# Causal masks of the max pass written in the maxima's own TensorE tile

### Which function is being tuned?

```python
def _L1_attn_ref(x, w_qkv):                 # x: (4, 1024, 128), 16 heads of width 8
    qkv = x @ w_qkv
    q, k, v = jnp.split(qkv, 3, axis=2)     # each to (B, H, T, D)
    att = jnp.einsum('bhqd,bhkd->bhqk', q, k) * scale
    causal = jnp.tril(jnp.ones((T, T), dtype=bool))
    att = jnp.where(causal, att, -jnp.inf)
    att = jax.nn.softmax(att, axis=-1)
    out = jnp.einsum('bhqk,bhkd->bhqd', att, v)
    return out.transpose(0, 2, 1, 3).reshape(B, T, C)

x = x + _layernorm(_L1_attn_ref(_layernorm(x), L1_attn_w_qkv))
```

### Which lines change?

The mask of a diagonal block (128 queries by 128 keys) was added by two matmuls a head, one for each half of the queries, each in a 64x64 quadrant of the array with an identity of 64 rows as weights and 128 mask columns moving; four quadrants served the two heads. Now each head's two matmuls stay on that head's own 64 array rows and all 128 columns of the array, the tile of its maxima. The weights are `pick_bf[rows, half, :]`, an identity of 64 placed at the columns of one half of the queries, zero for the other half. For the first half all 128 keys are written (the triangle, then the constant -1e30); for the second only the last 64 keys. The two heads now alternate from one matmul to the next. `make_masks` builds the new constants with more, smaller steps.

```diff
--- before.py
+++ after.py
@@ -145,6 +145,7 @@
         identity = sb("identity", [P, P])
         ident_bf = sb("ident_bf", [P, P], BF16)
         causal_bf = sb("causal_bf", [P, 2, P], BF16)
+        pick_bf = sb("pick_bf", [P, 2, P], BF16)
         zero_f = sb("zero_f", [P, P])
         causal_row = sb("causal_row", [P, CH])
         minus_half = sb("minus_half", [P, CT])
@@ -252,17 +253,23 @@
             nc.gpsimd.affine_select(out=zero_f[:, :], in_=zero_f[:, :], compare_op=ALU.is_ge, fill=NEG,
                                     base=0, pattern=[[-1, P]], channel_multiplier=1).then_inc(c_const, 1)
             pool.wait_ge(c_const, 4)
-            nc.gpsimd.tensor_copy(causal_bf[:, 0, :], zero_f[:, :]).then_inc(c_const, 1)
-            nc.gpsimd.memset(causal_bf[:, 1, :], 0.0).then_inc(c_const, 1)
             nc.gpsimd.memset(causal_row[:, 0:CH - P], 0.0).then_inc(c_const, 1)
             nc.gpsimd.tensor_copy(causal_row[:, CH - P:CH], zero_f[:, :]).then_inc(c_const, 1)
+            nc.gpsimd.memset(causal_bf[:, 0, :], NEG).then_inc(c_const, 1)
+            nc.gpsimd.memset(pick_bf.rearrange("p h q -> p (h q)"), 0.0).then_inc(c_const, 1)
             pool.wait_ge(c_const, 8)
-            nc.gpsimd.tensor_copy(causal_bf[0:64, 1, 64:128], zero_f[0:64, 0:64]).then_inc(c_const, 1)
+            nc.gpsimd.tensor_copy(causal_bf[0:64, 0, 0:64], zero_f[0:64, 0:64]).then_inc(c_const, 1)
             pool.wait_ge(c_const, 9)
-            nc.gpsimd.tensor_copy(causal_bf[64:128, 1, 0:64], zero_f[64:128, 64:128]).then_inc(c_const, 1)
+            nc.gpsimd.tensor_copy(causal_bf[64:128, 0, 0:64], zero_f[64:128, 64:128]).then_inc(c_const, 1)
             pool.wait_ge(c_const, 10)
-            nc.gpsimd.memset(causal_bf[64:128, 1, 64:128], NEG).then_inc(c_const, 1)
-            pool.wait_ge(c_const, 11)
+            for half in range(2):
+                for pr in range(2):
+                    rows = slice(64 * pr, 64 * pr + 64)
+                    nc.gpsimd.tensor_copy(pick_bf[rows, half, 64 * half:64 * half + 64], identity[rows, rows])\
+                        .then_inc(c_const, 1)
+                    pool.wait_ge(c_const, 11 + 2 * half + pr)
+            nc.gpsimd.tensor_copy(causal_bf[:, 1, 64:128], causal_bf[:, 0, 0:64]).then_inc(c_const, 1)
+            pool.wait_ge(c_const, 15)
 
         def fold(pe):
 
@@ -967,16 +974,13 @@
                                                       skip_group_check=True)
                         for q, k0, nk, o_ in segs:
                             if k0 + nk - 1 == q and not latent:
-                                for pr in range(2):
-                                    for half in range(2):
-                                        to = slice(64 * half, 64 * half + 64)
-                                        at = half if pr == 0 else 1 - half
-                                        rows = slice(64 * at, 64 * at + 64)
-                                        mm = nc.tensor.matmul(ps[to, bank[pr], (o_ + nk - 1) * P:(o_ + nk) * P],
-                                                              ident_bf[rows, rows], causal_bf[rows, pr, :],
-                                                              start=False, stop=True,
-                                                              tile_position=(64 * at, 64 * half),
-                                                              skip_group_check=True)
+                                for half in range(2):
+                                    keys_at = slice((o_ + nk - 1) * P + 64 * half, (o_ + nk) * P)
+                                    for pr in range(2):
+                                        rows = slice(64 * pr, 64 * pr + 64)
+                                        mm = nc.tensor.matmul(ps[:, bank[pr], keys_at], pick_bf[rows, half, :],
+                                                              causal_bf[rows, half, 64 * half:P],
+                                                              start=False, stop=half == 1, skip_group_check=True)
                         mm.then_inc(s_m, 1)
 
                     def value_row(n, i, g):
```

### What does the profiler show before the change?

How to read it: one execution, slowest core, us unless ns; L and a number is a source line. 1 busy time by engine, 2 the same in 40 slices (tenths; PEclk the granted TensorE clock), 3 DMA queues, 4 the chain that set the end, 5 groups by cost and what they waited for, 6 DMA issues and landing times. The chain is left out here.

```text
span 1896.0 us, 37330 instructions
## 1 busy us (share of the span) xinstructions
PE 1637.7 (86%) x12310; PEld 679.1 (36%) x12310; DVE 1312.5 (69%) x3162; ACT 1142.0 (60%) x1788; POOL 662.3 (35%) x1229
## 2 busy tenths in 40 slices
PE   5878788597899999999999888987699999999787
PEld 3321221243343333333333565544333333333233
DVE  6687888676677777777773246665598888889164
ACT  6699998543055555555556433333447777777755
POOL 6464655676222232322322001102412232232373
PEclk9799999799889999999999999898899999999997
DMA  8632334257322221313210410000612222222201
GB/s 239 135 68 55 64 65 126 56 126 169 69 45 52 57 64 41 79 43 67 53 42 24 144 45 1 0 0 22 204 28 44 49 49 49 50 49 65 49 26 45
DMA packets 91797, 125.90 MB, mean 66 GB/s; under 512 B 24501, under 2 KB 63797, under 8 KB 91398
## 3 DMA queue, kind: packets, MB, share of 16 engines
q1 hardware_dynamic: 89526, 121.17, 28.0%
q10 hardware_dynamic: 2096, 2.47, 0.5%
HBM read 75.90 MB, written 47.58 MB: 65 GB/s over the span
## 5 line engine op out<-in xcount | busy, mean ns | idle before, releaser
L1064 ACT ACTIVATE q_buf<-ps 128x1024 f32<-128x1024 f32 (+1 forms) x1152 | 864.1, 822 | 408.0 <-PE ps L939 401.2
L1129 POOL TENSOR_SCALAR_AFFINE_SELECT q_buf<-q_buf 128x256 f32<-128x256 f32 x768 | 364.7, 499 | 731.6 <-ACT q_buf L1064 601.0
L1186 DVE TENSOR_REDUCE o_sb<-ps 128x2 f32<-128x1024 f32 (+1 forms) x544 | 503.6, 969 | 103.0 <-PE ps L963 70.4
L997 PE MATMUL ps<-q_buf,v_buf 128*9 128x512 f32 (+7 forms) x4608 | 462.1, 496 | 58.7 <-POOL q_buf L1129 53.9
L939 PE MATMUL ps<-q_buf,k_buf 49*128 49x512 f32 (+3 forms) x1536 | 311.7, 506 | 0.0
L939 PE MATMUL ps<-q_buf 48*128 48x512 bf16 (+7 forms) x1536 | 260.1, 331 | 33.9 <-ACT q_buf L1064 27.0
L1174 DVE CUSTOM_DVE_ANT_0 pr_buf<-ps,causal_row 128x384 f32<-128x384 f32 (+3 forms) x512 | 223.4, 488 | 85.1 <-PE ps L963 82.4
L1246 DVE TENSOR_SCALAR q_buf<-q_buf 128x1024 f32<-128x1024 f32 x288 | 218.0, 765 | 57.4 <-ACT q_buf L1064 53.0
L997 PEld LDWEIGHTS ps<-q_buf,v_buf 128*9 128x9 f32 (+1 forms) x4608 | 94.0, 95 | 247.5 <-issue 135.0
L939 PEld LDWEIGHTS ps<-q_buf,k_buf 49*128 49x128 f32 x1536 | 133.8, 187 | 129.6 <-issue 54.5
L939 PEld LDWEIGHTS ps<-q_buf 48*128 48x128 bf16 (+1 forms) x1536 | 75.4, 94 | 282.2 <-ACT q_buf L1064 225.0
(11 more groups left out here) (187 smaller groups left out, 1648.8 us busy)
## 6 DMA issues: line engine op xcount, KB each, us to landing
q_buf<-qm_d SPq DMA_DIRECT2D x32, 384.0 KB, 6.9
qm_d<-pr_buf SPq DMA_DIRECT2D x80, 128.0 KB, 2.4
o_d<-pr_buf SPq DMA_DIRECT2D x16, 512.0 KB, 2.7
q_buf<-o_d SPq DMA_DIRECT2D x8, 1024.0 KB, 5.1
q_d<-q_buf SPq DMA_DIRECT2D x48, 128.0 KB, 2.1
k_d<-q_buf SPq DMA_DIRECT2D x48, 128.0 KB, 1.9
k_buf<-km_d SPq DMA_DIRECT2D x32, 192.0 KB, 6.7
q_buf<-q_d SPq DMA_DIRECT2D x60, 96.0 KB
```

The source lines that it names most:

```text
L997: mm = nc.tensor.matmul(ps[VW * j:VW * j + V_ROWS_OUT, o_bank + half % O_BUFS, lo * P:(lo + nq) * P], v, units(i, r, j)[:, 0, off * P:(off ...
L1064: nc.scalar.activation(units(i, g, WIDE * e, WIDE), ps[:, bank:bank + WIDE, :], ACT.Exp, scale=scale).then_inc(s_e, 1)
L1129: nc.gpsimd.affine_select(out=blk, in_=blk, compare_op=ALU.is_ge, fill=0.0, base=0, pattern=[[0, 2], [1, P]], channel_multiplier=-1)\
L1186: nc.vector.tensor_reduce(to, sc, AX_X, ALU.max).then_inc(s_mr, 1)
```

### How long did it take before?

| | before |
|---|---|
| median of 3 runs | 1894.47 us (1889.12 to 1911.62) |
| profiled execution | 1897.73 us, span 1896.0 us |
| TensorE matmuls, busy | 1637.7 us (86%), 12310 instructions |
| VectorE, busy | 1312.5 us (69%) |
| ScalarE, busy | 1142.0 us (60%) |
| the mask matmuls (L975) | 1024, from 1368.3 to 1760.0 us of the span |
| 1420 to 1700 us: TensorE, VectorE, ScalarE, GpSimd busy | 263.7, 245.1, 218.1, 80.6 us; granted clock 1.00 |

### What was expected?

The prediction took VectorE as nearest to the bound in the last 8-wide attention, waiting for masks. Four pairs x 0.15 us x 16 items save 10 us, giving a forecast of 1885 us, range 1872 to 1897 us.

### Faster or slower?

New time over old: 0.9952, so close to no change.

| | before | after |
|---|---|---|
| median of 20 runs each | 1894.31 us (1888.93 to 1918.79) | 1888.26 us (1881.3 to 1893.7) |
| ratio | | 0.9952, 95% interval 0.993 to 0.9973 |
| profiled span | 1896.0 us | 1885.7 us |
| TensorE, VectorE, ScalarE, GpSimd busy, 1420 to 1700 us | 263.7, 245.1, 218.1, 80.6 us | 253.1, 248.4, 221.8, 82.0 us |
| start of the second 8-wide attention (VectorE's memset) | 1361.58 us | 1359.32 us |

The kernel is faster by 0.5% (5 to 13 us by the interval, 6.05 us by the medians). In the traces the attention that was changed is 5.71 us shorter. The other 4.6 us between the two spans lie outside it, where only GpSimd's constants for the masks differ.

The account below looks back on a forecast made before the run.

Parts of the forecast that it names:

- The price of the masks in a first pair: On TensorE, masks of two blocks cost 0.34 us, new ones 0.16 us if heads overlap; 0.1 us saved if loads hinder.
- That masks ahead of a value row save less: In the last 8-wide attention, masks before a value row, which changes the tile anyway, save less; no size given.
- The bound: In the last 8-wide attention VectorE is nearest the bound, waiting 3.1 us an item, 2.2 us of it for masks.
- The sum: Last 8-wide attention: VectorE waits for about four of ten masked pairs an item; 4 x 0.15 us x 16 items, 10 us.
- That the rest turns into other waits: TensorE gets 1 to 1.8 us an item; what exceeds the four pairs VectorE waits for becomes other waits.
- The constants: Larger mask constants add about 1 us of GpSimd work at the end of the first projection, beside stores.
- The way to the other side: Weights don't hide, heads run one after another: some 0.4 us more a pair, four on the path, 1920 us; slower 0.03.

### Why the time was 6 us shorter, and where the prediction was right or wrong

**The main cause.** An item is four heads of one batch element, worked off in nine rows; in each row TensorE computes four scores, the maxima of two pairs of heads (with masks in five rows of nine), and a value row. Each row runs at the pace of a chain: TensorE's first score, ScalarE's exp of it, the fourth score that needs the exp's bank, the maxima and masks of the second pair of heads, the value row, the next first score. In four rows read from the two kernels it is 1.29 us from the first score to the second pair, whether the first pair has two masked blocks, one or none: what the first pair leaves over, TensorE waits for ScalarE. The change shortened the second pair's masks by 0.09 us in a row with one masked block (0.57 to 0.48 us) and by 0.07 us in a row with two (0.64 to 0.57 us). Two rows of the one and three of the other make 0.39 us; an item fell by 0.38 us, from 25.08 to 24.70 us, and the attention by 5.71 us. With the new masks in the second pair alone an item took 24.71 us, in the first pair alone 25.08 us, as before. The median of the whole kernel fell by 6.05 us, from 1894.31 to 1888.26 us.

**The price of the masks in a first pair: right.** The prediction costed the old masks of two blocks at 0.34 us of TensorE, start to start, and the new ones at 0.16 us by their 192 columns a block at the rate of the unmasked pair. The new ones take 0.17 us (a first pair of 0.39 us against 0.22 us without masks). The heads overlap and the weight loads, though wider (34.4 instead of 14.8 us busy in 280 us), don't hold them up: with 64 columns a block added back, an item grew by 0.22 us, which is 0.028 us for each of the eight blocks, the rate of the unmasked pair.

**That masks ahead of a value row save less: right, and more important than the prediction made it.** These are the second pairs, the very ones on the path, and they save 0.07 to 0.09 us, not the 0.15 us that the sum used for each pair on the path.

**The bound: wrong.** The prediction took VectorE as nearest to the bound, since its reductions were busy in 239 of 280 us and 24 us of its idle time ended at masks. By busy time alone TensorE was above it (263.7 against 245.1 us, though the ends of its matmuls are modelled). With the reductions of six rows in nine cut from 1.22 to 0.69 us, an item still took 24.71 us and VectorE only idled more. That an engine is 88% busy (245.1 of 280 us) and that its idle time ends at the changed instruction doesn't put it on the path. The sign of the path was elsewhere: in each row without masks TensorE waited 0.34 us for ScalarE ahead of the fourth score.

**The sum: near, and partly by luck.** It said 4 pairs x 0.15 us x 16 items, 10 us. It was 5 pairs x 0.076 us, or 0.38 us an item, 5.7 us in the attention as traced. The four pairs came from VectorE's waits, which were not the path; that their number lies near the five second pairs is chance. The saving of a pair was taken twice too large, and one pair too few made up for a part of it. The forecast of 1885 us lies 3.3 us from the median of 1888.26 us.

**That the rest turns into other waits: right.** TensorE saved more in the first pairs (0.56 to 0.39 us with two masked blocks, 0.49 to 0.30 us with one) and lost it again to the fourth score's wait for ScalarE. From 1420 to 1700 us, the idle time of the score matmuls released by ScalarE went from 15.0 to 26.9 us. These are the two lines of the list of waits, before and after (us in total, times, longest):

```profile
PE ps L939 <- ACT q_buf L1064: 15.0, 44, 0.3
```

```profile
PE ps L946 <- ACT q_buf L1068: 26.9, 102, 0.3
```

**The constants: right.** GpSimd is busy 1.03 us longer in the first 61 us (34.94 to 35.97 us), and the first attention starts no later (61.42 and 61.37 us).

**The way to the other side didn't come.** It needed the heads to run one after another and loads that don't hide; the new masks cost less than the old ones in every pair read.

**What made them cheaper.** With the second half's matmul put back to 128 columns, an item took 24.92 us: 0.22 us an item are fewer columns, 0.16 us are the maxima's tile, together with the wider weights and the heads in alternation, which no run parts from it. Before, the masks of a pair started 0.31 us after its maxima, where the next score without masks starts after 0.22 us; in the maxima's tile they start after 0.22 us too. TensorEngine Tiling (Array Packing) in the Trainium skill says, under Key Properties, that changing the tiling mode, not just the tile, drains the engine; by the 0.09 us of gap that went away with the 64x64 tile, the trace agrees. With equal columns the tile saves 0.16 us in a first pair with one masked block (0.49 to 0.33 us) and 0.11 us with two (0.56 to 0.45 us), in a second pair 0.06 us with one (0.57 to 0.51 us) and 0.02 us with two (0.64 to 0.62 us). The value row behind a second pair changes the tile in any case; that this is why it saves less was not tested by itself.

**What stays open.** The 20 runs of each give 5 to 13 us; the attention accounts for 5.7 us. The stages ahead of it vary on their own: over the eight profiled kernels it started between 1355.5 and 1366.5 us, with the same work ahead but for about 1 to 2 us of constants on GpSimd. The two latest starts, 1366.5 and 1364.0 us, are the two traces with a mean granted TensorE clock of 0.97 from 500 to 1060 us, where the other six have 0.98. Whole runs go with the clock as well: 19 more runs of the kernel before had, among others, spans of 1907.9 us at a mean granted clock of 0.941, 1897.3 us at 0.949 and 1886.4 us at 0.957. From 1420 to 1700 us it is 1.00, the level of 2.4 GHz, in all eight traces, so this difference lies outside that stretch. A straight line through these 19 runs and the 20 of the kernel after, an estimate, has 1.2 us of span for each 0.001 of clock and leaves 4.6 us between the two kernels, give or take 1.6 us. The attention's 5.7 us fit that, so these runs call for no gain beyond it. Why the clock differs from run to run, and whether the change has a part in it, was not tested.

### What carries over to other kernels?

Where two engines hand banks (here of TensorE's results) to and fro, time one period by an instruction that comes once in it, and follow who starts whom through one row; a saving counts only in the instances that stand in that chain (here the second pair of heads and not the first, though both ran the same code). A test of an engine that looks like the bound is cheap: cut its work by a quarter and see if the period moves. And once the chain is known, ask first what can be moved into its wait: to move the second pair ahead of the fourth score took 22 us off this attention, against 5.7 us for cheaper masks.

### What did the runs show that was not expected?

An item repeats to a few hundredths of a microsecond. From one item to the next, it took 25.08 us before and 24.70 us after, thirteen times in a row, while whole runs of the kernel before spread over 30 us (1888.93 to 1918.79 us). A difference of 6 us thus shows in one trace more sharply than in twenty timed runs. Not every kernel is so regular: with the second pair moved ahead of the fourth score items took 22.96 to 23.40 us.

The cost of a tile change depends on what follows. Four mask matmuls (one masked block, two heads) of equal columns in the 64x64 quadrants cost 0.16 us more than in the maxima's tile where a score came next, and 0.06 us more where the value row, itself in another tile (128 rows, four column groups), came next: there a gap is paid with either mask, 0.39 us from maxima to value row without any masks against 0.22 us from maxima to score. With two masked blocks the two figures are 0.11 and 0.02 us. The order of the heads and the width of the weights changed with the tile, so the figures are for all three.
